# Attention stack refill: four low-part moves on SyncE ahead of the maxima row, eight high-part moves on GpSimd

## What was changed

All eight moves from `part_h` are issued by GpSimd and counted on its semaphore; SyncE issues only the four from `part_l`. In SyncE's loop these four come ahead of the maxima row of the next pair, where they came behind it, and they no longer wait for `part_h`. The counts that the readers wait for follow.

```diff
-    MOVES, MOVES_H = 7, 5
+    MOVES, MOVES_H = 4, 8
...
             def move_stack(u, r):
-                hold(eng, passed, s_ph, CC * (u + 1))
                 hold(eng, passed, s_pl, CC * (u + 1))
                 hold(eng, passed, s_st, TILES * (u - 1))
                 for j in range(4):
-                    for n, part in enumerate((part_l, part_h) if j < 2 else (part_h, part_l)):
-                        if (j, n) != (3, 0):
-                            move_part(eng, part, r, j, n + 1, s_stk)
+                    move_part(eng, part_l, r, j, 1 if j < 2 else 2, s_stk)
...
+                if exists(i + 1):
+                    move_stack(u + 2, r)
                 if exists(i + r):
                     move_mrow(u + 1, 1 - r)
-                if exists(i + 1):
-                    move_stack(u + 2, r)
                 store_ctx(i, r)
...
                 for j in range(4):
-                    move_part(eng, part_h, r, j, 0, s_stkh)
-                move_part(eng, part_h, r, 3, 1, s_stkh)
+                    for n in (0, 2) if j < 2 else (0, 1):
+                        move_part(eng, part_h, r, j, n, s_stkh)
```

## What the kernel has to compute

```python
h = _layernorm(x) * (1 + ca) + sa
mixed = h @ Wqkv.T                       # split into q, k, v per head
attn = softmax(einsum('gqd,gkd->gqk', q, k) * norm, axis=-1)
ctx = einsum('gqk,gkd->gqd', attn, v)
x = x + ga * (ctx @ Wproj.T + bproj)
# then layer norm, shared expert and 32 routed experts
```

## Where the time went without the edit

| | before |
|---|---|
| median of 3 runs | 1501.69 us (1501.54 to 1502.58) |
| the profiled execution | 1503.74 us, span 1502.0 us |
| mean granted TensorE clock | 0.932 |
| PE / DVE / ACT / POOL busy | 1342.1 / 771.0 / 506.7 / 366.1 us |
| ACT part_h (L744) idle before it, until the moves land | 143.0 us in 14 waits |
| moves of part_h by POOL, x80, issue to landing | 2.9 us median |
| moves of part_l / part_h by SP, x64 / x48, issue to landing | 2.3 / 2.3 us median |
| maxima row by SP, x2, issue to landing in the hand-over at 422 us | 2.8 us median |

### Its profile

The page is one execution under the profiler, slowest core; times in us unless marked ns, Lnnn a source line. Parts: engine busy times, 40 slices in busy tenths (PEclk is TensorE's granted clock), DMA queues, the critical chain, the costliest instruction groups (busy, mean ns, idle before and its releaser), DMA issues. The chain is left out here.

```text
span 1502.0 us, 17935 instructions
## 1 busy us (share of the span) xinstructions
PE 1342.1 (89%) x5616; PEld 814.5 (54%) x5616; DVE 771.0 (51%) x1380; ACT 506.7 (34%) x879; POOL 366.1 (24%) x381
## 2 busy tenths in 40 slices
PE   5879999999999999999884777599999999999996
PEld 3655445444544444444332555456666666666775
DVE  6627544655555545565513889422232224222898
ACT  2422433444444444444441222222222223222342
POOL 2220132322222232322220367500000000001774
PEclk8997998999999999999987887699999999999998
DMA  6621122122222222211202752187657766754951
GB/s 231 224 63 37 43 57 64 34 48 53 64 50 57 57 56 64 50 35 45 57 16 72 224 175 84 58 340 302 269 219 291 268 232 228 310 226 185 312 183 63
DMA packets 72656, 204.55 MB, mean 136 GB/s; under 512 B 18559, under 2 KB 27631, under 8 KB 67738
## 3 DMA queue, kind: packets, MB, share of 16 engines
q1 hardware_dynamic: 55642, 180.75, 35.0%
q0 software_dynamic: 16960, 23.12, 5.9%
HBM read 162.34 MB, written 41.04 MB: 135 GB/s over the span
## 5 line engine op out<-in xcount | busy, mean ns | idle before, releaser
L785 DVE TENSOR_REDUCE mx<-ps_s 128x1 f32<-128x512 f32 x512 | 312.5, 681 | 140.1 <-PE ps_s L660 139.9
L757 ACT ACTIVATE probs<-ps_t 128x512 f32<-128x512 f32 x512 | 274.1, 608 | 235.8 <-PE ps_t L676 235.3
L660 PE MATMUL ps_s<-stack 96*128 96x512 f32 x512 | 229.7, 470 | 14.9 <-DVE mx L785 7.8
L688 PE MATMUL ps_o<-probs,v_one 128*64 128x512 f32 x1024 | 238.9, 609 | 0.0
L676 PE MATMUL ps_t<-stack 98*128 98x512 f32 x512 | 208.0, 420 | 9.7 <-DMA stack<-mrow 6.5
L660 PEld LDWEIGHTS ps_s<-stack 96*128 96x128 f32 x512 | 99.8, 196 | 108.4 <-DVE mx L785 92.5
L676 PEld LDWEIGHTS ps_t<-stack 98*128 98x128 f32 x512 | 98.0, 193 | 78.4 <-issue 40.6
L688 PEld LDWEIGHTS ps_o<-probs,v_one 128*64 128x64 f32 x1024 | 69.0, 139 | 131.7 <-issue 121.4
L1682 DVE TENSOR_TENSOR ws_l<-ws_raw,ws_h 128x1536 fp32r<-128x1536 f32 x44 | 77.2, 1757 | 110.3 <-ACT ws_h L1627 110.3
L1565 PE MATMUL ps_acc<-ws_h,wp_h 128*128 128x512 f32 x352 | 122.4, 409 | 3.7 <-DVE wp_h L1747 3.7
L1531 POOL MEMSET e_gu<- 128x4096 f32 x1 | 3.5, 3527 | 404.3 <-PE ps_m L1584 404.3
(11 more groups left out here) (199 smaller groups left out, 2006.6 us busy)
## 6 DMA issues: line engine op xcount, KB each, us to landing
e_gu<-in_wgu SPq DMA_DIRECT2D x16, 2816.0 KB, 9.4
ws_raw<-in_wsh SPq DMA_DIRECT2D x44, 768.0 KB, 8.2
e_da<-in_wd_a SPq DMA_DIRECT2D x16, 1024.0 KB, 5.4
stack<-part_h POOLq DMA_DIRECT2D x80, 128.0 KB, 2.9
stack<-part_l SPq DMA_DIRECT2D x64, 128.0 KB, 2.3
stack<-part_h SPq DMA_DIRECT2D x48, 128.0 KB, 2.3
e_db<-in_wd_b SPq DMA_DIRECT2D x16, 384.0 KB, 6.0
x_sb<-in_x SPq DMA_DIRECT2D x16, 256.0 KB, 4.4
```

The source lines that it names most:

```text
L660: eng.matmul(ps_s[m % BANKS][:], stack[0:STACK, r, hd, qt * P:(qt + 1) * P], stack[0:STACK, r, 2 + hd, cc * HALF:(cc + 1) * HALF], start=T ...
L688: mm = eng.matmul(ps_o[64 * hd:64 * hd + 64, cols], v_one[:, r, kt, hd].rearrange("p a d -> p (a d)"), probs[:, kt % DEEP, hd, cols], star ...
L757: eng.activation(probs[:, kt % DEEP, hd, cc * HALF:(cc + 1) * HALF], ps_t[tile % BANKS][:], ACT.Exp, scale=SCALE).then_inc(s_ex, 1)
L785: eng.tensor_reduce(mx[:, at, cc:cc + 1], ps_s[m % BANKS][:], AX.X, ALU.max)\
```

## A guess before measuring

The prediction took the sixteen hand-overs, ended by the low part or TensorE, as the bound; gains of 3.4 and 1 us less 2 us for the maxima row left 2.4 us, giving 1499.3 us, range 1495 to 1505.

## Measured

Slower: a run takes 1.1% more time than it did.

The changed kernel takes 1519.63 us (median of 4 runs, 1515.04 to 1526.31) against 1502.13 us beside it: ratio 1.0112, 95% interval 1.0066 to 1.0158. It is slower. The profiled execution, the shortest of the four at 1515.04 us, has a span of 1513.3 us, 11.3 us more than before, at a mean granted clock of 0.934 (before 0.932).

The account below looks back on a forecast made before the run.

Parts of the forecast that it names:

- the moves would end 1.5 to 2 us earlier: In the hand-over, SyncE's four moves are issued at GpSimd's release, not behind the maxima row; estimated 1.5 to 2 us earlier.
- The sum: Over the hand-overs: gains of 3.4 us and perhaps 1 us, less 2 us for the maxima row; 2.4 us left.
- The forecast's own estimate of the arrival: Maxima row behind SyncE's four moves: issues take 4.2 us, row issued by 425.9, lands at 428.7; TensorE asks at 428.78.
- the rival: Hand-overs: TensorE stalls for the late maxima row, perhaps with a lower clock; about 1508 us; slower by over 0.2%, chance 0.23.
- a gain of 0.49 us in about half of the hand-overs: Hand-overs where the late low part delays the context copy: earlier moves gain at most 0.49 us each, seven times, 3.4 us.
- the first kind: Hand-overs that VectorE's late low part ends, about half of them; earlier moves bring each forward by at most 0.49 us.
- the second kind: Hand-overs where the context copy waits for TensorE, 0.74 us at 433.36; earlier moves bring these forward by nothing.
- the 4.4 us of the sum: Gain in the hand-overs before the row's 2 us: 3.4 us from seven, perhaps 1 us from two looser ones.

## Review

### Why the prediction was wrong

The forecast was 1499.3 us, a little faster; it came out 1.1% slower (1519.63 us against 1502.13 us).

**The main cause.** The maxima row, two small transfers of 8 KB, reaches the stack too late, and TensorE stands still for it in the hand-over between two pairs of heads. It arrives 6.60 us after it is copied, where it took 3.66 us, and TensorE asks for it after 5.44 us when the projection runs at full clock. From the row's copy to the context copy, the hand-overs at full clock became 1.1 us longer for it (68.86 us for six instead of 62.23), the last one with moves 3.0 us. That the wait is the cost was shown by letting TensorE do its value products before it needs the row, with everything else of the change kept: the loss turned into a gain (ratio 0.9944 to the kernel before, 0.9923 to 0.9965), though the row was still late. That the order is needed for it was shown by putting the row ahead of the four moves again: 0.9954 (0.9935 to 0.9973). That it takes the eight moves on GpSimd too was shown by changing the order alone: 1.0011 (0.9991 to 1.0031).

**What the forecast had right.** It said that the moves would end 1.5 to 2 us earlier. The low part started 9.16 us after the row's copy before and 7.35 us after it with the change, 1.81 us earlier. It also named the late row as the strongest way to a slower kernel.

**The step that failed: the price of the late row.** The sum took 2 us from the whole kernel for the row's place behind four moves. With the row put ahead of them again, and all else of the change kept, the kernel's ratio to the one before went from 1.0112 to 0.9954: that place cost 1.6%, about 24 us by these medians and 17 us between the two profiled executions (1515.04 and 1498.03 us). Part of this is the clock: 7 of 13 projections started at half the clock with the change, one with the row ahead.

The forecast's own estimate of the arrival did not give 2 us. It had the row land at 428.7 in a hand-over that copies it at 422.12, so 6.6 us after the copy, and TensorE ask for it some 5.7 us after the copy at full clock: 0.9 us of standing still in each such hand-over. The trace has an arrival after 6.64 to 6.98 us and 1.06 to 1.35 us of standing still. But the stall went only into the rival, which got 1508 us and less than a quarter of the chance. The sum went on counting a gain of 0.49 us in about half of the hand-overs, the same kind that stalls. And it had no term for the last hand-over with moves, where no projection covers the row.

That the arrival came out so close was partly luck, as two errors cancel. In the hand-over at 297.50 us the row's issue began 1.14 us after the copy, where the estimate had 2.33: the four issues took 3.30 us and not 4.2, and began 0.5 us before GpSimd's. From there to TensorE's start it took 5.76 us (304.40 - 298.64) and not 4.3; the row's own two issues and its landing were taken from the kernel before, as 1.5 and 2.8 us, and now take 2.70 and 4.9 us (the second issue's landing counts from its start, so the two overlap). The longer issue is a matter of SyncE's queue: it took 2.90 us with the order alone changed, but 1.19 us from ScalarE with all twelve moves in flight. The longer landing goes with the moves that are started ahead of the row or beside it. In the last hand-over it was 2.9 us with five, 3.5 with eight, 3.9 with nine and 4.9 with twelve, from SyncE's queue or from ScalarE's.

This agrees with what the Trainium skill says (DMA: Bandwidth & Descriptors, Queues, rings and completion order): a DMA engine goes round the queues that have work, and a transfer's completion signal lands only after every earlier write of that engine, across its queues. By that, a row in a queue of its own takes turns with the moves, and its completion still waits for those of their writes that came earlier. The run that issued it from ScalarE agrees: the arrival was 5.88 us, where it was 6.60 in the crowded queue and 4.58 with SyncE's moves issued behind the row.

**A second step: hand-overs that could win nothing.** The forecast split the hand-overs into those that the low part ends, worth at most 0.49 us each, and those in which TensorE ends last, worth nothing. With the row ahead again both kinds became shorter: from the row's copy to the context copy it is about 10.0 us nearly everywhere, where it was about 10.4 us in the first kind and 11.2 to 11.7 us in the second. The second kind was slow because its projection began at half the clock, and with early moves and no wait for the row only one of 13 projections did, where 7 had before. So the good half of the change was worth 0.46% (0.27 to 0.65%), some 7 us and not the 4.4 us of the sum, and the row's wait took more than all of it.

**What stays open.** The sum by hand-overs explains the profiled execution, the shortest run, which is 11.3 us longer. The median is 17.5 us above the kernel before, and the longer runs have no trace of their own; their mean granted clock was 0.930, that of the profiled one 0.934. Why the clock falls for one projection and not for another isn't settled either. After the change, hand-overs in which TensorE stood still for the row and hand-overs at a granted clock of 0.66 mostly take turns. But with the products first nobody waits in the ordinary hand-overs and 3 of 13 projections still start low, and so do 3 of 13 with the products first and the old moves. These counts come from one trace of each kernel.

### What to carry to other kernels

A small transfer that the busiest engine waits for should be issued before the large ones that may land later. Here that brought its arrival from 6.60 to 4.58 us, while a queue of its own, with the large ones still ahead, brought it only to 5.88. When an estimate gives a stall in each round, it belongs in the sum with the number of rounds, and not only in a rival. Before transfers are started earlier, look at what else is in flight in that stretch and count its slack: here two edits that each fit into 1.8 us of slack, or nearly, were made together. Where the order of the waiting engine is free, put work that doesn't need the transfer first.

### What was not expected of the hardware

Moves that start together get through faster as a whole, 245 to 248 GB/s against 173 to 175, though each of them takes longer from issue to landing: 4.3 us on GpSimd and 4.0 us on SyncE (medians), where it was 2.9 and 2.3. The two 8 KB transfers between them took 4.9 us instead of 2.8. SyncE's issues of these two took 2.70 us instead of 1.49, or 2.90 us in the kernel with five moves on GpSimd, when four moves had just been issued ahead of them; with eight moves on GpSimd but none ahead on SyncE they took 1.16 us. What the row's arrival lost was nearly a sum: 1.9 to 2.0 us for four moves of 128 KB ahead of the row, 0.9 to 1.1 us for three more on the other queue.

The granted clock changed with the order of a few transfers, though TensorE does the same work: with the row first, 12 of 13 projections had 1.00 in the 5 us from the row's copy, where 7 of 13 had 0.66 to 0.73 before. Over the whole kernel its mean was 0.937 to 0.941 in all six runs with the row first, and 0.929 to 0.935 in the 16 runs of the kernel before beside them. What in the order decides it is not shown.
